# A transformer layer with FP4 feed-forward on eight cores: VectorE's last pass on x placed in the second hidden group, its transposes placed inside a down projection

## The chip, the cores and the metric

The kernel runs on one Trainium2 chip, on all 8 cores at once. Each core takes one of the 8 sequences of the batch and does the whole layer for it; nothing passes between cores. A core has five engines that run their own instruction streams and wait for each other by semaphores: TensorE (matrix products and transposes, PE in the rows), VectorE (DVE), ScalarE (ACT), GpSimd (POOL), and SyncE (SP), which only issues transfers here. The metric is device time in microseconds of the slowest core; lower is better.

## The reference

For each sequence of 2048 rows by 1024 columns: layer norm, attention with 16 heads of 64, rotary embedding and a causal mask, and the input added; then layer norm, the feed-forward part below, and its input added.

```python
def fp4_quant_dequant(x):
...
    xb = x.reshape(shape[:-1] + (shape[-1] // BLOCK, BLOCK))
    scale = jnp.max(jnp.abs(xb), axis=-1, keepdims=True) / 6.0
    scale = jnp.maximum(scale, jnp.float32(1e-12))
    xn = xb / scale
    idx = jnp.searchsorted(_MID, jnp.abs(xn))
    q = _GRID[idx] * jnp.sign(xn) * scale
    return q.reshape(shape)

def fp4_linear(x, w):
    xq = fp4_quant_dequant(x)
    wq = fp4_quant_dequant(w)
    return jnp.einsum('bsk,nk->bsn', xq, wq)

gate = fp4_linear(x, w_gate)
y = fp4_linear(x, w_up)
h = jax.nn.silu(gate) * y
return fp4_linear(h, w_down)
```

The gate and up products go from 1024 to 2816 columns, the down projection back. So both the normed input x and the hidden h are quantized in blocks of 16, row by row, while the kernel runs; the weights too, once.

## The kernel before

The kernel has two parts. In the first, up to about 720 us, it does the attention and, in the gaps of VectorE and ScalarE, quantizes and transposes the three feed-forward weights. Then come the output projection and the second layer norm's statistics. The second part is the feed-forward stage, the loop over `q` at L1454, with all weights in SBUF as bf16. Its unit is a tile `t` of 128 rows, 16 of them, and each tile has three groups `i` of hidden columns (`GR`): 1024, 1024 and 768 wide, so `q = 3t + i` runs over 48 groups. I call them group 0, 1 and 2.

For a group, the engines do this in turn:

- TensorE makes gate and up products in two chunks (`gate_up`, L1303; the matmuls are at L1318), reading x's transposed quantized rows `xqT`.
- ScalarE evicts them from PSUM as `h_u` (with silu, L1340) and `h_y` (L1345).
- VectorE multiplies the two (L1349) and quantizes the result in six steps: the block maximum (`q_reduce`, L300); a guard by GpSimd (`q_guard`, L306); the reciprocal (L312); the multiplication by it (`q_mul`, L317); then ScalarE takes magnitudes (`q_abs`, L322); then VectorE adds (`q_add`, L330), subtracts (`q_sub`, L335) and multiplies by the block scale into bf16 (`q_out`, L340, the last pass). The result is `hqb`.
- TensorE transposes `hqb` (`h_transpose`, L1285), ScalarE copies the transposes out of PSUM as `hqT` (L1291), and TensorE does the down projection of that group two groups later (`down`, L1362): 16 matmuls for a group of 1024, 12 for the one of 768. After group 2 of a tile VectorE adds the sum to the tile's rows (`residual`, L1379) and SyncE issues the output's transfer.

x goes through the same quantization, one tile ahead and spread over groups. For tile `t+2`, in tile `t`: ScalarE subtracts the mean at the end of group 1 (`sub_mean`, L1262), and in group 2 VectorE, GpSimd and ScalarE go from the block maximum to the magnitudes. For tile `t+1`, in group 0 of tile `t`, VectorE adds (L330), subtracts (L335) and makes the last pass (L340) into `xqb1`. The buffers `xu` and `xy`, the block scales `small[3]` and `xqb1` serve all tiles from the third on, which is why `sub_mean` waits for the last pass of the tile ahead (`xq_v`). In group 2 TensorE transposes `xqb1` (`x_transpose`, L1297), and ScalarE copies the result into one of two `xqT` buffers.

The order on each engine is the order in which this code calls the helpers: every engine runs its instructions strictly as listed, and waits where a listed semaphore value isn't reached. There is no scheduler in this stage. The first two tiles' x is quantized ahead of the loop.

Of the kernel before, what the change touches and what calls it, by code (L numbers as in the profile page):

```python
# [14 lines left out]
S, D, H = 2048, 1024, 16  # L15
NT = S // 128
# [75 lines left out]
def build_nc():  # L92
# [33 lines left out]
    def at(name, off, shape, dtype):  # L126
        return nc.alloc_sbuf_tensor_at(name, shape, dtype, offset=BASE + off)

    def mksem(name):
        return Sem(root.enter_context(nc.semaphore(name)))  # L130

    def mksems(name, n):
        return [mksem(f"{name}{i}") for i in range(n)]

    sPE, sACT, sDVE, sPOOL = (mksem(n) for n in ("sPE", "sACT", "sDVE",
                                                 "sPOOL"))
# [30 lines left out]
    def misc(name, shape, dtype, size):  # L167
# [64 lines left out]
          for i in range(2)]  # L232
# [25 lines left out]
    xqb1 = at("xqb1", OFF_B + 32768, [128, D], BF16)  # L258
# [3 lines left out]
           for i in range(2)]  # L262
    xqT = [at("xqT0", OFF_C + 8192, [128, KC, 128], BF16), xqT1]
    small = [[at(f"sm{i}_{n}", (OFF_C + 10240 + 512 * i if i < 3 else
                                OFF_E + 2048) + 256 * k, [128, 64], F32)
              for k, n in enumerate(("bm", "bmc"))] for i in range(4)]
# [15 lines left out]
    def pe(f, waits, cost=1.0):  # L282
        return sch.add("tensor", f, waits=waits, inc=sPE, cost=cost)
# [4 lines left out]
    def dve(f, waits, cost=1.2):  # L288
        return sch.add("vector", f, waits=waits, inc=sDVE, cost=cost)

    def blk(ap, F):
        return ap[:, 0:F].rearrange("p (b k) -> p b k", k=16)

    def bc16(tile, F):
        return tile.ap()[:, 0:F // 16].unsqueeze(2).broadcast_to(
            [128, F // 16, 16])


    def q_reduce(u, sm, F, waits):
        return dve((lambda v: v.tensor_reduce(  # L300
            sm[0][:, 0:F // 16], blk(u.ap(), F), AX.X, Alu.max,
            apply_absolute_value=True)), waits)

    def q_guard(sm, F, v1):
        nb = F // 16
        return sch.add("gpsimd", (lambda g: g.tensor_scalar(  # L306
            sm[1][:, 0:nb], sm[0][:, 0:nb], 6e-12, 1.0 / UNIT, Alu.max,
            Alu.mult)), waits=[(sDVE, v1)], inc=sPOOL, cost=0.4)

    def q_recip(sm, F, g2):  # L310
        nb = F // 16
        return dve((lambda v: v.reciprocal(sm[0][:, 0:nb], sm[1][:, 0:nb])),  # L312
                   [(sPOOL, g2)], cost=0.55)


    def q_mul(u, sm, F, v3):
        return dve((lambda v: v.tensor_tensor(  # L317
            blk(u.ap(), F), blk(u.ap(), F), bc16(sm[0], F), Alu.mult)),
            [(sDVE, v3)])
# [6 lines left out]
    def q_scale(u, y, sm, F, v3):  # L326
        return q_abs(u, y, F, q_mul(u, sm, F, v3))

    def q_add(u, y, F, a5):
        return dve((lambda v: v.scalar_tensor_tensor(  # L330
            u[:, 0:F], y[:, 0:F], MAGIC, u[:, 0:F], Alu.max, Alu.add)),
            [(sACT, a5)])

    def q_sub(u, y, F, v6):
        return dve((lambda v: v.scalar_tensor_tensor(  # L335
            y[:, 0:F], y[:, 0:F], MAGIC, u[:, 0:F], Alu.max, Alu.subtract)),
            [(sDVE, v6)])

    def q_out(y, sm, dst, F, v7, waits):
        return dve((lambda v: v.scalar_tensor_tensor(  # L340
            blk(dst.ap(), F), blk(y.ap(), F), NEG_SCALE, bc16(sm[1], F),
            Alu.mult, Alu.mult)), [(sDVE, v7)] + list(waits))
# [203 lines left out]
    with root, nc.Block() as block:  # L546
# [682 lines left out]
        xq_v = {}  # L1229
        xT_p = {}  # L1230
# [7 lines left out]
        d_p = {}  # L1238
# [11 lines left out]
        def xbuf(t):  # L1250
            return (xu0, xy0) if t < 2 else (xu, xy)
# [26 lines left out]
        def transposes(src, n, waits):  # L1278
            k = ctr["tr"] % 2
            ctr["tr"] += 1  # L1280

            def f(te):
                ins = None
                for j in range(n):
                    ins = te.transpose(psTs[k][:, j * 128:(j + 1) * 128],  # L1285
                                       src[:, j * 128:(j + 1) * 128], idn[:])
                return ins
            return k, pe(f, list(waits) + [(sACT, ps_free[k])])

        def untranspose(k, p, dst, n, waits):  # L1290
            a = act((lambda c: c.copy(  # L1291
                dst.ap().rearrange("p c f -> p (c f)")[:, 0:n * 128],
                psTs[k][:, 0:n * 128])), [(sPE, p)] + list(waits))
            ps_free[k] = a
            return a

        def x_transpose(t, waits=()):  # L1297
            k, xT_p[t] = transposes(xqb0 if t == 0 else xqb1, KC,
                                    [(sDVE, xq_v[t])] + list(waits))
            w = [(sPE, gu_p[t - 2])] if t >= 2 else []  # L1300
            xT_a[t] = untranspose(k, xT_p[t], xqT[t % 2], KC, w)
# [48 lines left out]
                h_u[hs][:, 0:gn], h_u[hs][:, 0:gn], h_y[hs][:, 0:gn],  # L1350
                Alu.mult)), [(sACT, u_free[k])])

        def down(q):
            t, i = divmod(q, 3)
            g0, gn = GR[i]

            def f(te):
                ins = None
                for jj in range(gn // 128):
                    j = g0 // 128 + jj  # L1360
                    for nh in range(2):
                        ins = te.matmul(  # L1362
                            psO[:, nh * 512:(nh + 1) * 512],
                            hqT[q % 2].ap()[:, jj, :],
                            wdT.ap()[:, 4 * nh:4 * nh + 4, j, :],
                            start=(j == 0), stop=(j == NJ - 1),
                            skip_group_check=True)
                return ins
            w = [(sACT, hT_a[q])]
            if q == 0:  # L1370
                w += [(sWD[j], wd_ld[j]) for j in range(3)]
                w.append((sDVE, res1[15]))
            if i == 0 and t >= 1:
                w.append((sDVE, res_v[t - 1]))
            d_p[q] = pe(f, w)

        def residual(t):
            r = t % 4
            res_v[t] = dve((lambda v: v.tensor_tensor(  # L1379
                x_t[r][:], x_t[r][:], psO[:], Alu.add)),  # L1380
                [(sPE, d_p[3 * t + 2])])
            out_st[t] = dma("sync", sFO[r], out_v[:, t, :], x_t[r][:],
                            [(sDVE, res_v[t])])
            if t + 4 < NT:
                load_xf(t + 4)
# [56 lines left out]
        def h_transpose(q):  # L1442
            n = GR[q % 3][1] // 128
            k, hT_p[q] = transposes(hqb[q % 2], n, [(sDVE, hq_v[q])])
            w = [(sPE, d_p[q - 2])] if q >= 2 else []
            hT_a[q] = untranspose(k, hT_p[q], hqT[q % 2], n, w)
# [7 lines left out]
        for q in range(NQ + 2):  # L1454
            t, i = divmod(q, 3)
            nxt = 2 <= t + 1 < NT
            if q < NQ:
                vh = gate_up(q)
                if i == 2 and t + 1 < NT:
                    x_transpose(t + 1)  # L1460
            if q >= 2:
                down(q - 2)

            if i == 1 and q <= NQ:
                h_transpose(q - 1)
            if q < NQ:
                u, y, sm = h_u[q % NH], h_y[q % NH], small[q % NH]
                F = GR[i][1]
                g3 = q_guard(sm, F, q_reduce(u, sm, F, [(sDVE, vh)]))

                if i == 0 and nxt:
                    xs = xbuf(t + 1)
                    v6 = q_add(*xs, D, ax5)
                if i == 1 and q >= 2:
                    residual(t - 1)
                if i == 2 and t + 2 < NT:
                    xs = xbuf(t + 2)
                    gx = q_guard(small[3], D, q_reduce(
                        xs[0], small[3], D, [(sACT, ax[t + 2])]))
                v4 = q_mul(u, sm, F, q_recip(sm, F, g3))  # L1480
                a5 = q_abs(u, y, F, v4)
            elif i == 1:
                residual(t - 1)
            if i != 1 and 1 <= q <= NQ:
                h_transpose(q - 1)
            if q < NQ:

                if i == 0 and nxt:
                    v7 = q_sub(*xs, D, v6)
                if i == 2 and t + 2 < NT:  # L1490
                    ax5 = q_scale(*xs, small[3], D,
                                  q_recip(small[3], D, gx))
                w = [(sPE, hT_p[q - 2])] if q >= 2 else []
                v8 = q_sub(u, y, F, q_add(u, y, F, a5))
                hq_v[q] = q_out(y, sm, hqb[q % 2], F, v8, w)
                if i == 0 and nxt:
                    xq_v[t + 1] = q_out(xs[1], small[3], xqb1, D, v7,
                                        [(sPE, xT_p[t])])
                if i == 1 and t + 2 < NT:
                    sub_mean(t + 2, [(sPE, wo_done)])  # L1500

# [93 lines left out]
```

How the kernel before makes its waits and increments, by code:

```python
                def f(ctx):  # L77
                    seen = {}
                    for waits, emit, inc, amt in steps:
                        for sem, val in waits:
                            if val > 0 and seen.get(sem, 0) < val:
                                ctx.wait_ge(sem.h, val)
                                seen[sem] = val
                        ins = emit(ctx)
                        if inc is not None:
                            ins.then_inc(inc.h, amt)
# [1415 lines left out]
        def final_wait(c):  # L1502
            for r in range(3):
                c.wait_ge(sFO[r].h, sFO[r].n)
            return c.wait_ge(sFO[3].h, sFO[3].n)
```

## Time and profile before

| | us |
|---|---|
| median of three runs | 1262.16 |
| the three runs | 1259.91, 1262.16, 1290.05 |
| profiled execution, its own time | 1270.63 |
| its span on the slowest core (core 4) | 1268.7 |
| spans of the eight cores | 1240.1 to 1268.7 |
| busy: TensorE, VectorE | 1075.4 (85%), 1010.6 (80%) |
| busy: ScalarE, GpSimd | 765.5 (60%), 142.0 (11%) |

The span runs from the first to the last instruction of a core. A row of a timeline has the start in us from the span's start, the duration in us, the engine, the line, the operation, what it writes and reads, and the shape; in brackets how long the engine was idle ahead of it and what released it. Instructions of one kind that follow each other are one row (x8). On VectorE and ScalarE a row's duration reaches past the start of an independent next one, so pitches are read from start to start. A matmul row's end is modelled, and overlaps the next start. All rows are of core 4.

### The profile page before, as it was taken

To read this page: it belongs to the slowest core of one execution; us is meant where nothing else is said; L and a number is where in the kernel's file an instruction comes from. 1 tells how busy PE (TensorE), PEld (TensorE's weight loads), DVE (VectorE), ACT (ScalarE), POOL (GpSimd) and SP (SyncE) were. 2 spreads that over 40 slices of the span, in tenths; PEclk is the share of its full clock that TensorE was granted. 3 is DMA by queue.
4 is the path that set the end of the run, shared out by engine and by line. 5 is a ranking of instruction groups with operands and counts; after the bars stand their busy time and mean duration, and the time that the engine had idled before them with its cause. 6 is when DMAs were issued, how large, how long until landed. Compare 5 with 4: busy or idle time off the path is not lost.

```text
span 1268.7 us, 18197 instructions; the slowest of 8 cores (1240.1 to 1268.7 us)
## 1 busy us (share of the span) xinstructions
PE 1075.4 (85%) x6112; PEld 451.4 (36%) x6112; DVE 1010.6 (80%) x1067; ACT 765.5 (60%) x1000; POOL 142.0 (11%) x229
## 2 busy tenths in 40 slices
PE   1898888988988788875799379999999999999996
PEld 0342223333322232221233135444444444444443
DVE  4597887678896989996874478889988888888875
ACT  3577878887887888886754454444444444444442
POOL 1001110111111020212310000000000000000000
PEclk9899999999998999997899679999999999999999
DMA  8947666757678584658899610000000000000000
GB/s 215 257 103 156 148 138 142 161 137 167 136 168 175 114 169 114 163 134 225 186 221 194 267 46 33 22 30 34 26 25 34 34 34 34 34 34 35 17 17 34
DMA packets 110747, 139.94 MB, mean 110 GB/s; under 512 B 77536, under 2 KB 81856, under 8 KB 109760
## 3 DMA queue, kind: packets, MB, share of 16 engines
q1 hardware_dynamic: 99248, 105.09, 32.8%
q0 software_dynamic: 9680, 27.40, 10.7%
q10 hardware_dynamic: 1728, 6.29, 1.7%
q8 instruction: 50, 0.82, 0.3%
q14 instruction: 41, 0.34, 0.1%
HBM read 96.29 MB, written 27.13 MB: 97 GB/s over the span
## 4 chain that ended last, share of the span: by engine, by line
DVE 32%; PE 23%; issue 16%; ACT 12%; DMA 12%; POOL 3%; SPq 1%; DVEq 1%; ACTq 0%; POOLq 0%
PE ps L689 5%; PE ps L977 5%; DVE h_u L317 4%; DVE h_u L1349 4%; DMA dn<-den 3%; PE ps L1318 3%; PE ps L933 3%; DVE sm_bm L300 3%; DVE h_u L330 3%; DVE h_y L335 3%; ACT h_y L322 2%; ACT PT L959 2%; PE ps L660 2%; DMA qx<-wd 2%; DVE qx L330 2%
## 5 line engine op out<-in xcount | busy, mean ns | idle before, releaser
L959 ACT ACTIVATE PT<-ps,nb 128x1024 bf16<-128x1024 f32 (+1 forms) x320 | 302.3, 992 | 13.3 <-PE ps L933 6.6
L322 ACT ACTIVATE h_y<-h_u 128x1024 f32<-128x1024 f32 (+1 forms) x48 | 47.3, 986 | 246.3 <-DVE h_u L317 246.3
L1318 PE MATMUL ps<-wgT,xqT 128*128 128x512 bf16 (+1 forms) x768 | 172.2, 368 | 6.3 <-ACT h_u L1340 4.7
L1318 PE MATMUL ps<-wuT,xqT 128*128 128x512 bf16 (+1 forms) x768 | 169.5, 364 | 0.0
L933 PE MATMUL ps<-qk 64*128 64x512 bf16 (+3 forms) x640 | 118.2, 361 | 59.2 <-ACT PT L959 34.4
L1362 PE MATMUL ps<-wdT,hqT 128*128 128x512 bf16 x704 | 161.1, 381 | 6.3 <-ACT hqT L1291 6.3
L689 PE MATMUL ps<-xlT,wqk 128*128 128x512 bf16 x512 | 128.8, 397 | 25.4 <-ACT PT L959 24.2
L977 PE MATMUL ps<-PT,vat 128*64 128x512 bf16 (+3 forms) x640 | 122.6, 380 | 1.6 <-ACT PT L959 1.2
L977 PE MATMUL ps<-PT,ones 128*64 128x512 bf16 (+3 forms) x640 | 115.4, 358 | 0.0
L1318 PEld LDWEIGHTS ps<-wuT,xqT 128*128 128x128 bf16 x768 | 75.9, 99 | 79.0 <-issue 3.7
L1318 PEld LDWEIGHTS ps<-wgT,xqT 128*128 128x128 bf16 x768 | 74.0, 99 | 78.2 <-issue 11.0
L330 DVE SCALAR_TENSOR_TENSOR qx<-qy,qx 128x1024 f32<-128x1024 f32 (+1 forms) x68 | 80.6, 1186 | 26.1 <-ACT qy L322 26.0
L933 PEld LDWEIGHTS ps<-qk 64*128 64x128 bf16 x640 | 35.4, 93 | 183.3 <-issue 182.2
L1362 PEld LDWEIGHTS ps<-wdT,hqT 128*128 128x128 bf16 x704 | 68.5, 98 | 86.4 <-issue 8.5
L306 POOL TENSOR_SCALAR qs_bmc<-qs_bm 128x64 f32<-128x64 f32 (+1 forms) x68 | 51.8, 761 | 384.8 <-DVE qs_bm L300 335.9
L306 POOL TENSOR_SCALAR sm_bmc<-sm_bm 128x64 f32<-128x64 f32 (+1 forms) x64 | 38.1, 595 | 505.2 <-DVE sm_bm L300 505.2
L340 DVE SCALAR_TENSOR_TENSOR qq<-qy,qs_bmc 128x1024 bf16<-128x1024 f32 (+1 forms) x68 | 80.1, 1179 | 14.4 <-DMA wgT<-qq 10.9
L300 DVE TENSOR_REDUCE qs_bm<-qx 128x64 f32<-128x1024 f32 (+1 forms) x68 | 80.1, 1178 | 12.5 <-DMA qx<-wd 7.5
L1143 PE MATMUL ps<-wo_b,vat 128*128 128x512 bf16 x256 | 64.4, 397 | 24.1 <-DVE x_t L1161 21.3
L322 ACT ACTIVATE qy<-qx 128x1024 f32<-128x1024 f32 (+1 forms) x68 | 70.5, 1037 | 23.6 <-DVE qx L317 23.4
L317 DVE TENSOR_TENSOR qx<-qx,qs_bm 128x1024 f32<-128x1024 f32 (+1 forms) x68 | 80.9, 1189 | 4.2
L335 DVE SCALAR_TENSOR_TENSOR qy<-qy,qx 128x1024 f32<-128x1024 f32 (+1 forms) x68 | 80.5, 1185 | 3.3
(91 smaller groups left out, 1511.3 us busy)
## 6 DMA issues: line engine op xcount, KB each, us to landing
qx<-wu SPq DMA_DIRECT2D x22, 512.0 KB, 3.7
qx<-wg SPq DMA_DIRECT2D x22, 512.0 KB, 4.3
x_a<-x SPq DMA_DIRECT2D x16, 512.0 KB, 17.1
qx<-wd SPq DMA_DIRECT2D x16, 512.0 KB, 5.2
x_t<-x POOLq DMA_DIRECT2D x16, 512.0 KB, 11.7
out<-x_t SPq DMA_DIRECT2D x16, 512.0 KB, 2.6
sw<-qk SPq DMA_DIRECT2D x56, 128.0 KB, 2.7
rb<-rscr POOLq DMA_DIRECT2D x28, 256.0 KB, 5.2
```

The lines of the kernel that those rows point to most:

```text
L300: return dve((lambda v: v.tensor_reduce(sm[0][:, 0:F // 16], blk(u.ap(), F), AX.X, Alu.max, apply_absolute_value=True)), waits)
L306: return sch.add("gpsimd", (lambda g: g.tensor_scalar(sm[1][:, 0:nb], sm[0][:, 0:nb], 6e-12, 1.0 / UNIT, Alu.max, Alu.mult)), waits=[(sDVE ...
L317: return dve((lambda v: v.tensor_tensor(blk(u.ap(), F), blk(u.ap(), F), bc16(sm[0], F), Alu.mult)), [(sDVE, v3)])
L322: return act((lambda c: c.activation(y[:, 0:F], u[:, 0:F], AFT.Abs, scale=2.0 ** 22)), [(sDVE, v4)] + list(y_free))
L330: return dve((lambda v: v.scalar_tensor_tensor(u[:, 0:F], y[:, 0:F], MAGIC, u[:, 0:F], Alu.max, Alu.add)), [(sACT, a5)])
L335: return dve((lambda v: v.scalar_tensor_tensor(y[:, 0:F], y[:, 0:F], MAGIC, u[:, 0:F], Alu.max, Alu.subtract)), [(sDVE, v6)])
L689: ins = te.matmul(PS[k].ap()[:, 0:512], wqk[p % 2].ap()[:, kc, which * 128:which * 128 + 128], xlT.ap()[:, kc, tb * 512:(tb + 1) * 512], s ...
L933: ins = te.matmul(PS[k].ap()[:, 512 * h + o:512 * h + 512], q[r, 1, kc * 128:(kc + 1) * 128], q[r, 0, qb * 512 + o:(qb + 1) * 512], start= ...
L959: exp_a[n] = act((lambda c: c.activation(PT[j].ap()[:, :, o:512], sc[:, :, o:512], AFT.Exp, bias=nb12.ap(), scale=0.125)), ws, cost=0.31 + ...
L977: ins = te.matmul(od[64 * h:64 * h + 64, dst + o:dst + 512], lhs, PT[j].ap()[:, h, o:512], start=(kc == 0), stop=(kc == 4 * qb + 3), skip_ ...
L1318: ins = te.matmul(bank[:, 0:cn], xqT[t % 2].ap()[:, kc, :], w.ap()[:, n0:n1, kc, :], start=(kc == 0), stop=(kc == KC - 1))
L1362: ins = te.matmul(psO[:, nh * 512:(nh + 1) * 512], hqT[q % 2].ap()[:, jj, :], wdT.ap()[:, 4 * nh:4 * nh + 4, j, :], start=(j == 0), stop=( ...
```

## The change

Two things move, and nothing is added or taken away. VectorE's last pass on x for the next tile was issued at the end of group 0, behind the group's own last pass; now it is issued in group 1, between the call of the magnitudes and the addition. The transposes of that x were issued in group 2 between the gate and up products and the down projection; now `down` takes a function that it calls after half of its columns, and the transposes are issued there.

```diff
-        def down(q):
+        def down(q, between=None):
             t, i = divmod(q, 3)
             g0, gn = GR[i]
 
-            def f(te):
+            def f(te, j0, j1):
                 ins = None
-                for jj in range(gn // 128):
+                for jj in range(j0, j1):
                     j = g0 // 128 + jj
                     for nh in range(2):
                         ins = te.matmul(
...
-            d_p[q] = pe(f, w)
+            n, m = gn // 128, gn // 256 if between else 0
+            if between:
+                pe(lambda te: f(te, 0, m), w)
+                between()
+                w = []
+            d_p[q] = pe(lambda te: f(te, m, n), w)
...
             if q < NQ:
                 vh = gate_up(q)
-                if i == 2 and t + 1 < NT:
-                    x_transpose(t + 1)
             if q >= 2:
-                down(q - 2)
+                down(q - 2, (lambda: x_transpose(t + 1))
+                     if i == 2 and t + 1 < NT else None)
...
                 if i == 0 and nxt:
                     v7 = q_sub(*xs, D, v6)
+                if i == 1 and nxt:
+                    xq_v[t + 1] = q_out(xs[1], small[3], xqb1, D, v7,
+                                        [(sPE, xT_p[t])])
                 if i == 2 and t + 2 < NT:
                     ax5 = q_scale(*xs, small[3], D,
                                   q_recip(small[3], D, gx))
                 w = [(sPE, hT_p[q - 2])] if q >= 2 else []
                 v8 = q_sub(u, y, F, q_add(u, y, F, a5))
                 hq_v[q] = q_out(y, sm, hqb[q % 2], F, v8, w)
-                if i == 0 and nxt:
-                    xq_v[t + 1] = q_out(xs[1], small[3], xqb1, D, v7,
-                                        [(sPE, xT_p[t])])
```

VectorE's order, from group 0's last passes to group 1's addition, in the kernel before (`hqb` is the quantized hidden group, `xqb` the quantized x, `x_t` the rows of the residual add):

```order
 L340 SCALAR_TENSOR_TENSOR hqb_140<-h_y_129,sm_bmc 128x1024
-L340 SCALAR_TENSOR_TENSOR xqb_138<-xy,sm_bmc 128x1024
-L1349 TENSOR_TENSOR h_u_127<-h_u_127,h_y_130 128x1024
-L300 TENSOR_REDUCE sm_bm<-h_u_127 128x64
-L1379 TENSOR_TENSOR x_t_116<-x_t_116,ps 128x1024
-L312 RECIPROCAL sm_bm<-sm_bmc 128x64
-L317 TENSOR_TENSOR h_u_127<-h_u_127,sm_bm 128x1024
```

and the same place in the changed kernel:

```order
+L1349 TENSOR_TENSOR h_u_127<-h_u_127,h_y_130 128x1024
+L300 TENSOR_REDUCE sm_bm<-h_u_127 128x64
+L1384 TENSOR_TENSOR x_t_116<-x_t_116,ps 128x1024
+L312 RECIPROCAL sm_bm<-sm_bmc 128x64
+L317 TENSOR_TENSOR h_u_127<-h_u_127,sm_bm 128x1024
+L340 SCALAR_TENSOR_TENSOR xqb_138<-xy,sm_bmc 128x1024
 L330 SCALAR_TENSOR_TENSOR h_u_127<-h_y_130,h_u_127 128x1024
```

One row moved: the last pass on x stood directly behind the hidden group's, and stands between group 1's multiplication and its addition. (L1384 is the residual add under its new line number.)

On TensorE, group 2 of a tile, the difference of the two orders, from the last gate and up chunk to the next hidden transposes:

```order
 L1318 MATMUL ps<-wgT,xqT_143 128x256 x8
 L1318 MATMUL ps<-wuT,xqT_143 128x256 x8
+L1362 MATMUL ps<-wdT,hqT_141 128x512 x8
 L1285 MATMUL ps<-idn_b,xqb_138 128x128 x8
-L1362 MATMUL ps<-wdT,hqT_141 128x512 x16
+L1362 MATMUL ps<-wdT,hqT_141 128x512 x8
 L1285 MATMUL ps<-idn_b,hqb_140 128x128 x8
```

The eight transposes of x stood ahead of the 16 down matmuls and stand between the first and the second eight. The rows of ScalarE, GpSimd and SyncE read the same in both orders, in the same sequence.

## Rows read from the trace of the kernel before

**Rows 1.** Timeline of VectorE in one tile: start, duration, line, operation, idle before.

```profile
1039.28 1.22 DVE L335 SCALAR_TENSOR_TENSOR xy<-xy,xu 128x1024 f32<-128x1024 f32 x1
...
1040.62 1.23 DVE L330 SCALAR_TENSOR_TENSOR h_u<-h_y,h_u 128x1024 f32<-128x1024 f32 x1
...
1044.49 1.22 DVE L340 SCALAR_TENSOR_TENSOR xqb<-xy,sm_bmc 128x1024 bf16<-128x1024 f32 x1
...
1045.63 1.22 DVE L1349 TENSOR_TENSOR h_u<-h_u,h_y 128x1024 f32<-128x1024 f32 x1
...
1048.09 1.21 DVE L1379 TENSOR_TENSOR x_t<-x_t,ps 128x1024 f32<-128x1024 f32 x1
...
1049.87 1.23 DVE L317 TENSOR_TENSOR h_u<-h_u,sm_bm 128x1024 f32<-128x1024 f32 x1
...
1052.34 1.23 DVE L330 SCALAR_TENSOR_TENSOR h_u<-h_y,h_u 128x1024 f32<-128x1024 f32 x1 [1.25 <-ACT h_y L322]
...
1055.00 1.23 DVE L340 SCALAR_TENSOR_TENSOR hqb<-h_y,sm_bmc 128x1024 bf16<-128x1024 f32 x1
```

**Rows 2.** Timeline of VectorE: residual adds of other tiles.

```profile
786.53 1.21 DVE L1379 TENSOR_TENSOR x_t<-x_t,ps 128x1024 f32<-128x1024 f32 x1
...
1080.73 1.21 DVE L1379 TENSOR_TENSOR x_t<-x_t,ps 128x1024 f32<-128x1024 f32 x1
...
1211.31 1.21 DVE L1379 TENSOR_TENSOR x_t<-x_t,ps 128x1024 f32<-128x1024 f32 x1
```

**Rows 3.** Table by stretch: length; busy PE, PEld, DVE, ACT, POOL; clock; DMA share, GB/s.

```profile
1033.40:1066.05 32.65, 30.51 (x171) 15.25 (x170) 28.90 (x28) 15.08 (x21) 2.48 (x4) 1.00 0.09 33
```

**Rows 4.** List of waits, 820 to 1200: us together, times, longest.

```profile
PE ps L1285 <- DVE hqb L340: 24.4, 22, 1.9
```

**Rows 5.** Timeline of TensorE: tile 1, then the tile of rows 1.

```profile
794.82 0.61 PE L1285 MATMUL ps<-idn_b,hqb 128*128 128x128 bf16 x8 [1.01 <-DVE hqb L340]
...
1041.77 2.75 PE L1362 MATMUL ps<-wdT,hqT 128*128 128x512 bf16 x12
...
1044.72 0.61 PE L1285 MATMUL ps<-idn_b,hqb 128*128 128x128 bf16 x8 [0.20 <-DVE hqb L340]
...
1050.37 0.61 PE L1285 MATMUL ps<-idn_b,xqb 128*128 128x128 bf16 x8
...
1050.81 3.62 PE L1362 MATMUL ps<-wdT,hqT 128*128 128x512 bf16 x16
...
1056.38 0.61 PE L1285 MATMUL ps<-idn_b,hqb 128*128 128x128 bf16 x8 [1.95 <-DVE hqb L340]
...
1056.82 1.89 PE L1318 MATMUL ps<-wgT,xqT 128*128 128x512 bf16 x8
```

**Rows 6.** Timeline of ScalarE in the tile of rows 1.

```profile
1039.46 1.06 ACT L322 ACTIVATE h_y<-h_u 128x1024 f32<-128x1024 f32 x1 [6.15 <-DVE h_u L317]
...
1042.83 0.70 ACT L1345 ACTIVATE h_y<-ps,rstd_all 128x512 f32<-128x512 f32 x1
...
1051.19 1.06 ACT L322 ACTIVATE h_y<-h_u 128x1024 f32<-128x1024 f32 x1 [4.75 <-DVE h_u L317]
...
1052.15 1.14 ACT L1262 ACTIVATE xu<-x_t,negm_all 128x1024 f32<-128x1024 f32 x1
...
1055.04 1.02 ACT L1291 COPY xqT<-ps 128x1024 bf16<-128x1024 bf16 x1
```

**Rows 7.** Instructions writing the quantized x: ns shortest, median, longest; first, last start us.

```profile
L340 DVE SCALAR_TENSOR_TENSOR xqb<-xy,sm_bmc x16: 1218/1218/1227, 720.1 to 1207.7; 128x1024 bf16<-128x1024 f32 x16
```

**Rows 8.** Timeline of TensorE where its clock is low.

```profile
990.69 0.61 PE L1285 MATMUL ps<-idn_b,hqb 128*128 128x128 bf16 x8 [1.94 <-DVE hqb L340]
...
991.13 2.89 PE L1318 MATMUL ps<-wgT,xqT 128*128 128x512 bf16 x8
...
993.81 2.62 PE L1318 MATMUL ps<-wuT,xqT 128*128 128x512 bf16 x8
```

**Rows 9.** Table by stretch, one microsecond of rows 8.

```profile
993.00:994.00 1.00, 1.00 (x4) 0.42 (x3) 0.95 (x2) 0.00 (x0) 0.25 (x1) 0.50 0.00 0
```

## The prediction

> **What bounds the kernel now.** I read the feed-forward stage first, since the change lies only there, as a table by stretch and then as the timeline of one tile on each engine. One tile of 128 rows is the unit: the same VectorE instruction, the residual add, recurs at 1048.09 and at 1080.73, 32.64 us later, and from 786.53 to 1211.31 there are 13 such steps, 32.68 us each [rows 1, 2]. In one of them TensorE is busy for 30.51 us and VectorE for 28.90 [rows 3]. By busy time TensorE looks like the bound. The reader should see that it isn't: in the list of waits TensorE waits 22 times, 24.4 us together in 380 us, for one thing, `hqb`, the quantized hidden rows that VectorE writes [rows 4]. In the tile I follow these are 0.20 us ahead of group 0's transposes and 1.95 us ahead of group 1's [rows 5], and 30.51 + 0.20 + 1.95 is 32.66, the tile. So TensorE has 2.15 us to spare and follows VectorE.
>
> VectorE on its side is idle for 32.65 - 28.90 = 3.75 us of the tile by the table. The largest single piece is 1.25 us in group 1: the multiplication `h_u` ends at 1049.87 + 1.23 = 1051.10, ScalarE makes the magnitudes from 1051.19 to 1052.25, and only then can the addition start, at 1052.34 [rows 1, 6]. In group 0 the same place is filled: the subtraction of x (`xy`) runs from 1039.28 to 1040.50 beside ScalarE's magnitudes, which end at 1040.52, and the addition starts at 1040.62 [rows 1, 6]. VectorE's order of work, with that hole in it, sets the tile.
>
> **The change, step by step.** First, VectorE's last pass on x leaves the end of group 0. It stands there at 1044.49, and the next instruction starts at 1045.63: 1.14 us of pitch (it lasts 1.22, but an independent successor overlaps its end) [rows 1]. Removed: 1.14 us, on the path.
>
> Second, the same instruction enters group 1's hole. In the old clock it would start 1.14 us after the multiplication, the same pitch, at 1051.01, and end at 1052.23. The addition can start 1.14 after it, at 1052.15, and waits for ScalarE until 1052.34 anyway. Added: nothing; what hides it is the 1.06 us of ScalarE's magnitudes. Group 0 is the proof: with a 1.22 us instruction in the hole the addition starts 0.10 us behind ScalarE's end, with an empty hole 0.09 [rows 1, 6]. Without that cover it would cost its full 1.14 and the change would be worth nothing; these are the bounds, 0 and 1.14, and I take 0 because group 0 is the same pattern.
>
> Third, what the earlier group 1 needs, all times now counted from an unmoved `hqb` of group 0. Its first product, at 1044.49, needs ScalarE's eviction, done at 1042.83 + 0.70 = 1043.53; the residual add, at 1046.95, needs the down projection that ends at 1041.77 + 2.75 = 1044.52 [rows 5, 6]. Neither waits. Group 1's `hqb` starts at 1053.86 instead of 1055.00, and TensorE's transposes of it at 1055.24 instead of 1056.38. The down projection ahead of them ends at 1050.81 + 3.62 = 1054.43, so of the 1.95 us of waiting 0.81 stays: TensorE doesn't become the bound. Over the tile: 32.64 - 1.14 = 31.50 against its 30.51.
>
> Fourth, x's transposes move behind the first half of the down projection. A matmul of it takes (3.62 - 2.75)/4 = 0.22 us (16 against 12 of them), so a half is 1.74 us; the first half starts where the transposes started, 1050.37, and they follow at 1052.11 [rows 5]. Their input is ready at 1051.09 (multiplication 1048.73, last pass from 1049.87, 1.22 long): no wait, 1.0 us in hand. At their old place, 1050.37, TensorE would have waited some 0.8 us, just the 0.81 that stays. The sum of TensorE's work is the same; the move itself is worth nothing and costs nothing, with bounds of 0 and 0.8 us.
>
> Fifth, ScalarE. Its mean subtraction for tile t+2 waits for that last pass, which has become late: in the new clock it could start at 1052.15 - 1.14 = 1051.01, and starts at about 1051.18. Behind it are queued group 2's four evictions and the copy of x's transposes out of PSUM, all 0.17 us later. The copy then ends at 1055.04 - 1.14 + 0.17 + 1.02 = 1055.09, and the next tile's first matmul, which reads it, is due at 1056.82 - 1.14 = 1055.68 [rows 5, 6]: 0.59 us in hand. No order on the SyncE and GpSimd queues changes, so the output's DMAs only come 1.14 us earlier with the residual add.
>
> **Sum.** Of 16 last passes on x two lie ahead of the tile loop, so 14 move, the last of them at 1207.7 [rows 7]: 14 x 1.14 = 16.0 us. Two small deductions. In tile 1 TensorE's wait is 1.01 us and not 1.95, as it comes late from the start of the stage [rows 5]: 0.13 of the 1.14 is lost. And where TensorE's clock falls, it has less to spare: at 991.13 two groups of 8 matmuls took 2.68 and 2.46 us, where 8 x 0.22 = 1.74 is usual, at a granted clock of 0.50, the lower level [rows 8, 9]. That is 1.66 us lost, which now meets 1.0 us of slack instead of 2.15; up to 0.7 comes through. I take 0.5 for both. Together -15.5 us. The profiled execution took 1270.63 us (span 1268.7), which gives 1255.1; it lay 8.5 above the median of the runs, 1262.16, and from that median the forecast is **1246.6 us**, -1.2%.
>
> **A rule against it.** The drop at 991.13 came right behind a wait of TensorE and eight transposes [rows 8]. In the tile I follow eight transposes take 0.44 us from their start to that of the next matmul, 1050.37 to 1050.81, 55 ns for 128 columns, which is the upper of the clock's two levels, 2.4 GHz; the granted clock is 1.00 over the whole tile [rows 3, 5]. The Trainium skill, "TensorE: Matmul & The Clock Gate", section "Part 4: PE-mode transpose", says that the fast clock doesn't engage for transposes. By it eight of them amid the down projection would run at 1.2 GHz and could leave the second half there. The rows differ, and by them the sum stands; what a drop behind them would cost is the last rival. By the rows alone I expect no more drops than before, since the long wait ahead of such a drop shrinks from 1.95 to 0.81.
>
> **The rivals.**
> 1. *TensorE takes over* (or ScalarE's copy of x comes late). For it: TensorE's margin is 1.0 us in a tile, the copy's 0.59. Against it: both margins are of the size of the gain, in rows that repeat to 0.01 us. If half of the gain is lost so: 14 x 0.57 = 8, 1254.
> 2. *The hole isn't free, or x's last pass is made up elsewhere*: the change doesn't do what it says. It would need the addition to slip by 1.14; group 0 speaks against it. 1262, no change.
> 3. *Faster by far.* Over 2% needs 25 us, 1.8 us a tile. TensorE's 2.15 us would allow it, but VectorE would have to lose another 0.66 us, and its other waits (for evictions, for GpSimd) aren't touched. About 1236, from a favourable set of runs at best.
> 4. *Slower: TensorE's clock falls oftener*, at x's transposes amid the down projection. Price by the rows: 1.66 us of TensorE's time per drop. It decides from the point where 30.51 + 1.66 n passes 32.65, n = 1.3 drops in a tile; with two in each, 33.83 us, 14 x 1.2 = 17 us more, 1279. For it: the drop at 991.13 stands behind transposes. Against it: one such drop in the stretch of 14 tiles (the mean step, 32.68 against 32.64, leaves no room for many).
>
> **How the numbers follow.** Forecast as worked out, 13 to 16 us gained: 0.80. TensorE or the copy takes part of it: 0.08. No change: 0.06. Far faster: 0.04. Slower by the clock: 0.02. The lowest run lies 2.3 us below the median and the profiled one 8.5 above it, so the forecast with its scatter and the first rival give 1240 to 1257 as the range; it leaves out nearly all of rivals 2 to 4. Two per cent, about what a measurement of this kernel can tell from no change, is 25 us: faster than 1237 has 0.05 (rival 3 and scatter), slower than 1287 has 0.02, within it 0.93.
>
> **What would show it.** In the changed profile: the residual add every 31.50 us; VectorE's addition `h_u` in group 1 without the 1.25 us ahead of it, and starting some 0.1 us behind ScalarE's magnitudes; TensorE's wait for group 1's `hqb` near 0.8, that for group 0's still near 0.2; no wait ahead of x's transposes; the mean subtraction about 0.2 us behind the magnitudes. The forecast is wrong if x's last pass or the magnitudes last longer when side by side, if the step stays at 32.6 with a new wait on VectorE, or if stretches at the lower clock turn up in most tiles.

## The result, and the profile after

| | before | after |
|---|---|---|
| median, us | 1262.21 (4 runs, 1259.91 to 1290.05) | 1246.89 (4 runs, 1242.58 to 1249.29) |
| profiled execution, its own time, us | 1270.63 | 1242.58 |
| its span on the slowest core, us | 1268.7 (core 4) | 1241.0 (core 5) |

The ratio of after to before is 0.9882, with a 95% interval of 0.9853 to 0.9912: 1.2% faster, 15.3 us by the medians. The run of 1290.05 us lies 2.4% above the fastest and is left out of the ratio, which compares fast runs alone. The forecast was 1246.6, with a range of 1240 to 1257 and 0.93 on a change within 2%.

The same views as before, now of the changed kernel's slowest core, core 5. First VectorE in one tile, with the residual adds of this and three other tiles (start, duration, line, operation, idle before):

```profile
772.65 1.21 DVE L1384 TENSOR_TENSOR x_t<-x_t,ps 128x1024 f32<-128x1024 f32 x1
...
1024.70 1.21 DVE L1384 TENSOR_TENSOR x_t<-x_t,ps 128x1024 f32<-128x1024 f32 x1
...
1026.48 1.22 DVE L317 TENSOR_TENSOR h_u<-h_u,sm_bm 128x1024 f32<-128x1024 f32 x1
1027.62 1.22 DVE L340 SCALAR_TENSOR_TENSOR xqb<-xy,sm_bmc 128x1024 bf16<-128x1024 f32 x1
...
1028.96 1.23 DVE L330 SCALAR_TENSOR_TENSOR h_u<-h_y,h_u 128x1024 f32<-128x1024 f32 x1
...
1056.21 1.21 DVE L1384 TENSOR_TENSOR x_t<-x_t,ps 128x1024 f32<-128x1024 f32 x1
...
1182.38 1.21 DVE L1384 TENSOR_TENSOR x_t<-x_t,ps 128x1024 f32<-128x1024 f32 x1
```

The residual add recurs after 31.51 us (1024.70 to 1056.21), where it took 32.64 [rows 1, 2]. The 13 steps from the first to the fourteenth take 409.73 us, where they took 424.78: 15.05 us less. The row with 1.25 us of idle time ahead of it, group 1's addition [rows 1], has lost its bracket: x's last pass fills the place, and the addition starts 0.10 us behind the end of ScalarE's magnitudes, from 0.09. The magnitudes are the first row of ScalarE's timeline:

```profile
1027.80 1.06 ACT L322 ACTIVATE h_y<-h_u 128x1024 f32<-128x1024 f32 x1 [3.61 <-DVE h_u L317]
1028.93 1.15 ACT L1262 ACTIVATE xu<-x_t,negm_all 128x1024 f32<-128x1024 f32 x1
...
1031.84 1.02 ACT L1291 COPY xqT<-ps 128x1024 bf16<-128x1024 bf16 x1
```

The magnitudes last 1.06 us beside the last pass, as without it [rows 6]. The mean subtraction starts 1.13 us behind their start, where it was 0.96 [rows 6]: the 0.17 us that it now waits for the last pass. TensorE in the same tile:

```profile
1022.47 0.61 PE L1285 MATMUL ps<-idn_b,hqb 128*128 128x128 bf16 x8 [0.19 <-DVE hqb L340]
...
1028.11 1.89 PE L1362 MATMUL ps<-wdT,hqT 128*128 128x512 bf16 x8
1029.84 0.61 PE L1285 MATMUL ps<-idn_b,xqb 128*128 128x128 bf16 x8
1030.29 1.89 PE L1362 MATMUL ps<-wdT,hqT 128*128 128x512 bf16 x8
1032.99 0.61 PE L1285 MATMUL ps<-idn_b,hqb 128*128 128x128 bf16 x8 [0.81 <-DVE hqb L340]
1033.43 1.89 PE L1318 MATMUL ps<-wgT,xqT 128*128 128x512 bf16 x8
```

x's transposes follow the first half of the down projection without a wait. The wait ahead of group 1's hidden transposes is 0.81 us, from 1.95, and that ahead of group 0's 0.19, from 0.20 [rows 5]. The copy of x ends at 1032.86, 0.57 us ahead of the matmul that reads it, at 1033.43. The list of waits over 340 us and the table of one tile say the same of the stage:

```profile
PE ps L1285 <- DVE hqb L340: 11.2, 22, 0.8
```

```profile
1011.15:1042.65 31.50, 30.50 (x172) 15.26 (x170) 28.89 (x28) 15.19 (x21) 2.48 (x4) 1.00 0.10 34
```

TensorE's and VectorE's work in a tile are what they were, 30.50 and 28.89 us [rows 3]; the tile around them is 1.15 us shorter. The two profiled spans differ by 27.7 us, and not all of that is the change: the slowest core came to its first residual add at 786.53 before and at 772.65 after. On the eight cores that point lies between 756 and 787 before, and between 753 and 773 after, and the change takes only 1.14 us out of VectorE's order ahead of it. So the medians, not the two spans, carry the result.

### The profile page after: what moved, and what is told of

Read it like the earlier page. It is cut to its first block, busy times and chain, and to the rows that moved or that the text cites. A ratio compares the mean times of both kernels' runs of the same rounds, so it can differ in the third digit from the quotient of the medians.

```text
span 1241.0 us, 18210 instructions; the slowest of 8 cores (1221.2 to 1241.0 us)
## 1 busy us (share of the span) xinstructions
PE 1066.9 (86%) x6112; PEld 448.4 (36%) x6112; DVE 1010.5 (81%) x1067; ACT 766.1 (62%) x1000; POOL 141.1 (11%) x229
## 4 chain that ended last, share of the span: by engine, by line
DVE 36%; issue 18%; PE 16%; ACT 12%; DMA 12%; POOL 4%; SPq 1%; DVEq 1%; ACTq 0%; POOLq 0%
DVE h_u L317 4%; DVE h_u L1349 4%; DVE sm_bm L300 4%; PE ps L977 3%; DMA dn<-den 3%; PE ps L689 3%; DVE h_y L335 3%; DVE h_u L330 3%; ACT h_y L322 3%; DVE qs_bm L300 2%; DVE qx L330 2%; PE ps L933 2%; PE ps L660 2%; DVE sm_bm L312 2%; POOL qs_bmc L306 2%
## 5 line engine op out<-in xcount | busy, mean ns | idle before, releaser
L1362 PE MATMUL ps<-wdT,hqT 128*128 128x512 bf16 x704 | 164.8, 383 | 6.3 <-ACT hqT L1291 6.3
L689 PE MATMUL ps<-xlT,wqk 128*128 128x512 bf16 x512 | 124.6, 387 | 27.0 <-ACT PT L959 25.8
L689 PEld LDWEIGHTS ps<-xlT,wqk 128*128 128x128 bf16 x512 | 46.0, 99 | 95.9 <-issue 52.0
```

The source lines that it names most:

```text
L689: ins = te.matmul(PS[k].ap()[:, 0:512], wqk[p % 2].ap()[:, kc, which * 128:which * 128 + 128], xlT.ap()[:, kc, tb * 512:(tb + 1) * 512], s ...
L1362: ins = te.matmul(psO[:, nh * 512:(nh + 1) * 512], hqT[q % 2].ap()[:, jj, :], wdT.ap()[:, 4 * nh:4 * nh + 4, j, :], start=(j == 0), stop=( ...
```

## The experiments

All kernels from here on have one thing besides their own edit: where the kernel moves a quantized weight block by a transposing transfer, they copy it as it is. So the weights' layout is left out of what they compute. The transfers lie in the attention part; the feed-forward stage keeps its instructions. Line numbers are one or two higher.

```diff
-            return ctx.dma_start_transpose(out=out, in_=in_)
+            return ctx.dma_start(
+                out=out, in_=in_.rearrange("p (c f) -> p c f", f=128))
```

What can be compared among them is the step of the residual add, read on each of the eight cores, and the totals of those that were run side by side. The table has them all; a lengthened tile is a step at least 0.3 us longer than its neighbours, on one core and not on all, among 8 x 13 steps (104) from the first to the fourteenth residual add. One step is longer on every core and isn't counted: the twelfth, 31.63 us, in the kernels with a step of 31.50, and the seventh, 31.26, in the last one.

| kernel | undisturbed step, us | TensorE's waits in a tile, us | lengthened tiles | total as a share of that of the kernel before, run beside it |
|---|---|---|---|---|
| before | 32.64 | 1.95, 0.20 | 8 | |
| after | 31.50 | 0.81, 0.19 | 0 | 0.9882 (0.9853 to 0.9912) |
| before, plain copies | 32.64 | 1.94, 0.19 | 9 | 0.9864 (0.9762 to 0.9966) |
| after, plain copies | 31.50 | as after | 0 | 0.9706 (0.9652 to 0.9760) |
| last pass alone | 31.50 | 0.70 ahead of x's, 0.20 | 0 | 0.9713 (0.9668 to 0.9759) |
| transposes alone | 32.64 | 1.94, 0.19 | 15 | 0.9829 (0.9779 to 0.9879) |
| last pass uncovered | 32.63 | 1.94, 0.19 | 3 | one run, 1244.28 us |
| 8 more transposes | 31.50 | 0.36, 0.18 | 0 | one run, 1230.19 us |
| 24 more transposes | 31.50 to 31.53 | none | 0 | one run, 1229.51 us |
| before, 16 more transposes | 32.63 | 1.04, 0.18 | 0 | one run, 1244.35 us |
| after, plain copies, again | 31.50 | as after | 0 | 0.9745 (0.9715 to 0.9776) |
| x's magnitudes later | 30.91 | 0.57 | 0 | 0.9674 (0.9645 to 0.9703) |

### The two kernels with plain copies

> The kernel before, except that each quantized block of a feed-forward weight is copied by a plain transfer where it was transposed by the transfer: the weights' layout is left out of the computation, and everything in the feed-forward stage keeps its instructions, shapes and order. It is the base of the runs that follow. Every theory: step of the residual add 32.64 us as in the kernel before, waits of 1.95 and 0.20 us on TensorE, 1.25 us on VectorE in group 1. The attention part, where the transfers lie, may be shorter or longer by a few tens of us, so its total says nothing about the change.

> The changed kernel with the same plain copies of the weights (their layout is left out). Every theory: step 31.50 us, waits of 0.81 and 0.19 us on TensorE; total 15 to 16 us less than the base with plain copies, if the exchange leaves the feed-forward stage as it was.

The exchange leaves the stage as it was: 32.64 and 31.50 us, and TensorE's waits in the base, ahead of group 1's hidden transposes, are the old ones:

```profile
1028.44 0.61 PE L1286 MATMUL ps<-idn_b,hqb 128*128 128x128 bf16 x8 [1.94 <-DVE hqb L341]
```

The base's total is 1.4% below that of the kernel before: its first residual add comes at 748 to 759 us on the eight cores, from 756 to 787, so it is the part ahead of the stage that is shorter. From base to changed kernel the ratio falls from 0.9864 to 0.9706, 1.6%. The base's own interval is 2% wide, so this agrees with the 1.2% of the change and can't tell more.

### The last pass alone

```diff
                 if i == 2 and t + 1 < NT:
+                    x_transpose(t + 1)
             if q >= 2:
-                down(q - 2, (lambda: x_transpose(t + 1))
-                     if i == 2 and t + 1 < NT else None)
+                down(q - 2)
```

(against the changed kernel, so that only the last pass is moved.)

> With plain copies of the weights (their layout is left out). Only the last pass on x is moved into group 1; x's transposes stay ahead of the down projection. Theory A (VectorE's order sets the tile, the last pass is free in the gap, TensorE has slack): step 31.50 us, as in the changed kernel. TensorE now waits ahead of x's transposes, by the changed trace from 1028.11 (where the down projection starts there) until the last pass is done at 1028.84, so 0.7 to 0.9 us, and this eats the 0.81 us wait ahead of group 1's hidden transposes, which falls to 0 to 0.1. Total as the changed kernel with plain copies, within 2 us. Theory B (the transposes' move carries part of the gain): TensorE comes late, step 31.7 to 32.3, total 3 to 11 us above it.

VectorE's residual adds, and TensorE from x's transposes on:

```profile
982.33 1.21 DVE L1385 TENSOR_TENSOR x_t<-x_t,ps 128x1024 f32<-128x1024 f32 x1
...
1013.84 1.21 DVE L1385 TENSOR_TENSOR x_t<-x_t,ps 128x1024 f32<-128x1024 f32 x1
```

```profile
1018.12 0.61 PE L1286 MATMUL ps<-idn_b,xqb 128*128 128x128 bf16 x8 [0.70 <-DVE xqb L341]
1018.56 3.62 PE L1363 MATMUL ps<-wdT,hqT 128*128 128x512 bf16 x16
1022.12 0.61 PE L1286 MATMUL ps<-idn_b,hqb 128*128 128x128 bf16 x8
```

The step is 31.51 us and the total the changed kernel's (0.9713 against 0.9706). TensorE waits 0.70 us, now ahead of x's transposes, and no longer ahead of group 1's hidden ones: the wait has moved, as theory A has it. Theory B, by which the step would be 31.7 us or more, falls.

### The transposes alone

```diff
-                if i == 1 and nxt:
-                    xq_v[t + 1] = q_out(xs[1], small[3], xqb1, D, v7,
-                                        [(sPE, xT_p[t])])
...
                 hq_v[q] = q_out(y, sm, hqb[q % 2], F, v8, w)
+                if i == 0 and nxt:
+                    xq_v[t + 1] = q_out(xs[1], small[3], xqb1, D, v7,
+                                        [(sPE, xT_p[t])])
```

> With plain copies of the weights (their layout is left out). Only x's transposes are moved into the middle of the down projection; the last pass on x stays at the end of group 0. Theory A: VectorE's order is as before, step 32.64 us with 1.25 us of idle time ahead of group 1's addition and 1.95 us of waiting ahead of group 1's hidden transposes; total as the base with plain copies. Theory B: part of the gain shows, step 32.3 or less, total 5 us or more below the base. Theory C (transposes amid matmuls pull TensorE's clock down): stretches at the lower clock in more tiles than before, where 9 were seen on the eight cores between 800 and 1200 us; mean step above 32.75.

The step is 32.64 us, TensorE waits as in the kernel before, and the total (0.9829) lies within the base's interval. So this half of the change is worth nothing by itself, and theory B falls. Theory C isn't settled by the count alone: 15 lengthened tiles, in one execution, against 8 in the kernel before (the expectation's ninth lies behind the fourteenth residual add) and 9 in its form with plain copies. The place speaks against it. By tables of one microsecond a row, on every core of all twelve profiles, there are 35 stretches at the lower level between the first and the fourteenth residual add, one in each of the 35 lengthened tiles and none in another. Each begins within 2 us behind the start of its tile's group 1 hidden transposes, so behind the wait, and none at x's transposes. One on core 4 of this run:

```profile
949.35 0.61 PE L1286 MATMUL ps<-idn_b,xqb 128*128 128x128 bf16 x8
949.80 1.89 PE L1363 MATMUL ps<-wdT,hqT 128*128 128x512 bf16 x8
953.64 0.61 PE L1286 MATMUL ps<-idn_b,hqb 128*128 128x128 bf16 x8 [1.95 <-DVE hqb L341]
954.08 2.76 PE L1319 MATMUL ps<-wgT,xqT 128*128 128x512 bf16 x8
```

```profile
955.00:956.00 1.00, 1.00 (x4) 0.39 (x3) 1.00 (x2) 0.00 (x0) 0.37 (x1) 0.50 0.00 0
```

### The last pass without cover

```diff
                 if i == 1 and q >= 2:
                     residual(t - 1)
+                if i == 1 and nxt:
+                    xq_v[t + 1] = q_out(xs[1], small[3], xqb1, D, v7,
+                                        [(sPE, xT_p[t])])
```

(and taken from its place behind the magnitudes.)

> With plain copies of the weights (their layout is left out). As the changed kernel, but the last pass on x stands between group 1's residual add and its reciprocal, so it has left group 0 but is not beside ScalarE's magnitudes. Theory A (the cover is what makes it free): the gap of 1.25 us ahead of group 1's addition is back, the pass costs its 1.14 us, step 32.64 us. Theory B (it is enough that the pass no longer stands behind group 0's last pass): step 31.50.

VectorE in this kernel:

```profile
1018.37 1.21 DVE L1385 TENSOR_TENSOR x_t<-x_t,ps 128x1024 f32<-128x1024 f32 x1
1019.50 1.22 DVE L341 SCALAR_TENSOR_TENSOR xqb<-xy,sm_bmc 128x1024 bf16<-128x1024 f32 x1
1020.64 0.54 DVE L313 RECIPROCAL sm_bm<-sm_bmc 128x64 f32<-128x64 f32 x1
1021.28 1.22 DVE L318 TENSOR_TENSOR h_u<-h_u,sm_bm 128x1024 f32<-128x1024 f32 x1
1023.76 1.23 DVE L331 SCALAR_TENSOR_TENSOR h_u<-h_y,h_u 128x1024 f32<-128x1024 f32 x1 [1.25 <-ACT h_y L323]
...
1051.01 1.21 DVE L1385 TENSOR_TENSOR x_t<-x_t,ps 128x1024 f32<-128x1024 f32 x1
```

The 1.25 us are back, and the step is 32.64 us (1018.37 to 1051.01): the same work in the same group, moved by two instructions, is worth the whole 1.13 us. So leaving group 0 isn't enough: what makes the last pass free is the cover of ScalarE's magnitudes.

### How much room TensorE has

```diff
-                for j in range(n):
+                for j in [j for _ in range(reps) for j in range(n)]:
```

(with `reps` 2 or 4 for x's transposes from tile 2 on, else 1.)

> With plain copies of the weights (their layout is left out). As the changed kernel, with x's eight transposes done twice in place, from tile 2 on: 0.44 us more of TensorE's work in each tile. If TensorE has about 1.0 us to spare in a tile (waits of 0.81 and 0.19): step still 31.50, wait ahead of group 1's hidden transposes 0.37. If TensorE is already the bound: step 31.9.

> With plain copies of the weights (their layout is left out). As the changed kernel, with x's eight transposes done four times in place: 1.32 us more of TensorE's work in each tile. If TensorE has 1.0 us to spare: its waits for hidden rows are gone and it sets the step, 30.51 + 1.32 = 31.83 us. If it has no slack: 32.8. If it has more than it looks: 31.50.

TensorE with x's transposes done twice:

```profile
1017.89 1.06 PE L1286 MATMUL ps<-idn_b,xqb 128*128 128x128 bf16 x16
1018.78 1.89 PE L1364 MATMUL ps<-wdT,hqT 128*128 128x512 bf16 x8
1021.04 0.61 PE L1286 MATMUL ps<-idn_b,hqb 128*128 128x128 bf16 x8 [0.36 <-DVE hqb L341]
```

and four times, with two residual adds of VectorE:

```profile
1017.45 1.95 PE L1286 MATMUL ps<-idn_b,xqb 128*128 128x128 bf16 x32
1019.24 1.89 PE L1364 MATMUL ps<-wdT,hqT 128*128 128x512 bf16 x8
1020.96 0.61 PE L1286 MATMUL ps<-idn_b,hqb 128*128 128x128 bf16 x8
```

```profile
1011.42 1.21 DVE L1386 TENSOR_TENSOR x_t<-x_t,ps 128x1024 f32<-128x1024 f32 x1
...
1042.92 1.21 DVE L1386 TENSOR_TENSOR x_t<-x_t,ps 128x1024 f32<-128x1024 f32 x1
```

Eight more cost nothing, as expected (0.36 us of waiting left). With 24 more, TensorE would be the bound at 31.83 us if its room were the 1.0 us that the trace shows as waits. Its waits for hidden rows are indeed gone, but the step is still 31.50, the expectation's third case (31.51 to 31.53 as a mean over 13 steps, by core, where it is 31.51 to 31.52 in the changed kernel). From the first of 32 transposes to the next matmul it takes 1.79 us, where eight take 0.45 (1029.84 to 1030.29 in the changed kernel): 1.34 us more work fitted into waits that the trace showed as 0.81 and 0.19. So TensorE's need in the changed kernel is about 31.50 - 1.34 = 30.16 us, not 30.5. An end of a matmul row is modelled, and lies some 0.17 us behind the point from which the next could follow: 16 matmuls from 1050.81, with a pitch of 0.216 (8 in 1.73 us, 1028.11 to 1029.84 in the changed kernel), could be followed from 1054.27 on, where the row ends at 1054.43 [rows 5]. Two waits that read 0.17 us too small each are the 0.34 that the 1.00 us of waits lacks to 1.34. In the one step behind these 13, where VectorE has no x left to prepare, the 24 more do cost: 31.03 to 31.09 us, where both kernels take 29.85.

The 32 transposes take 56 ns each, and the table by stretch has their clock at the upper level (1.00, ahead of the DMA share):

```profile
1017.50:1019.20 1.70, 1.70 (x33) 1.70 (x32) 1.60 (x2) 1.18 (x3) 0.00 (x0) 1.00 0.32 125
```

The Trainium skill, "TensorE: Matmul & The Clock Gate", section "Part 4: PE-mode transpose", says that the fast clock doesn't engage for transposes. These rows, of transposes amid matmuls, don't agree with it.

### Where the low clock came from

> The base with plain copies of the weights (their layout is left out), with x's eight transposes done three times in place: 0.88 us more of TensorE's work in each tile, so the wait ahead of group 1's hidden transposes falls from 1.95 to about 1.07 us, while VectorE's order, and by theory A the step of 32.64 us, stay. It asks where TensorE's lower clock in this stage comes from: on the eight cores 8 tiles were lengthened by it in the kernel before, 9 in the base with plain copies, 15 with the transposes alone moved, none in the three kernels with the last pass moved. If the length of TensorE's wait makes it: none or nearly none here. If the length of the step does: again 8 to 15.

```profile
1024.36 1.50 PE L1286 MATMUL ps<-idn_b,xqb 128*128 128x128 bf16 x24
1025.70 3.62 PE L1364 MATMUL ps<-wdT,hqT 128*128 128x512 bf16 x16
1030.36 0.61 PE L1286 MATMUL ps<-idn_b,hqb 128*128 128x128 bf16 x8 [1.04 <-DVE hqb L341]
```

The edit is that of the last two, with `reps` 3, on the base. The wait is 1.04 us, the step still 32.63, and no tile on any core is lengthened. So it is not the length of the step: with the old step and a shorter wait the low clock is gone. In the eight profiles with waits of 1.04 us and less there were none at all, and 3 to 15 in each of the four with waits of 1.9 us (before, its form with plain copies, the transposes alone, the last pass uncovered). Each count is of one execution. The edit shortens the wait and gives TensorE more to do, both at once, and no run tells the two apart; why some tiles are hit and the others not stays open too.

How a fall reaches the step, the tile of rows 8 shows, in the kernel before:

```profile
1000.77 1.23 DVE L1349 TENSOR_TENSOR h_u<-h_u,h_y 128x1024 f32<-128x1024 f32 x1 [0.90 <-ACT h_y L1345]
```

TensorE's up product comes late for ScalarE's last eviction of the next tile's group 0, and VectorE's product waits for that 0.90 us, where it waits 0.50 in an undisturbed tile. In all 35 lengthened tiles this wait is some 0.90 us, or 1.18 in the twelfth step, and the step is longer by 0.40 us, or 0.68. In the step behind the fourteenth residual add, where VectorE has no x to prepare, a fall costs more: 31.54 us on core 1 of the kernel before, where 29.85 is usual.

### A shorter order for VectorE

After the change VectorE waits 0.51 us in each tile for ScalarE's last eviction of group 0, ahead of which ScalarE makes x's magnitudes. In the changed kernel the product that waits is this row:

```profile
1042.68 1.23 DVE L1349 TENSOR_TENSOR h_u<-h_u,h_y 128x1024 f32<-128x1024 f32 x1 [0.51 <-ACT h_y L1345]
```

This kernel puts the magnitudes behind the evictions.

```diff
             if q < NQ:
                 vh = gate_up(q)
+                if i == 0 and nxt:
+                    ax5 = q_abs(*xbuf(t + 1), D, vx)
...
-                    ax5 = q_scale(*xs, small[3], D,
-                                  q_recip(small[3], D, gx))
+                    vx = q_mul(xs[0], small[3], D,
+                               q_recip(small[3], D, gx))
```

> The changed kernel with plain copies of the weights (their layout is left out), once more, as the neighbour of the next run: step 31.51 us, total 1231 as the first time.

> With plain copies of the weights (their layout is left out). As the changed kernel, but ScalarE makes x's magnitudes behind the four evictions of the next tile's group 0 and no longer ahead of them. In the changed kernel VectorE waits 0.51 us for the last of these evictions, which ends at 1011.07 there; with the magnitudes (a pitch of 0.96 us) behind, TensorE's last up product, ending near 1008.99, sets it, and the product of gate and up can follow VectorE's last pass at once, 0.60 us earlier. Theory A (VectorE's order still sets the tile, TensorE needs 30.16 us by the run with 24 more transposes): step 30.90 us, total 8 us below the neighbour, TensorE's wait for group 0's hidden rows gone and that for group 1's near 0.4. Theory B (the shorter chain is eaten by TensorE, which comes late in group 0 already): step 31.3 to 31.5, total less than 3 us below. Theory C (x's addition in group 0 now waits for the later magnitudes): a new wait on VectorE ahead of it, step 31.5 or more.

ScalarE's last eviction and x's magnitudes behind it, then VectorE's last pass of group 2 and the product of group 0, and TensorE's wait ahead of group 1's hidden transposes, with two residual adds:

```profile
1020.76 0.71 ACT L1346 ACTIVATE h_y<-ps,rstd_all 128x512 f32<-128x512 f32 x1
1021.33 1.08 ACT L323 ACTIVATE xy<-xu 128x1024 f32<-128x1024 f32 x1
```

```profile
1004.70 1.21 DVE L1385 TENSOR_TENSOR x_t<-x_t,ps 128x1024 f32<-128x1024 f32 x1
...
1021.21 0.96 DVE L341 SCALAR_TENSOR_TENSOR hqb<-h_y,sm_bmc 128x768 bf16<-128x768 f32 x1 [0.17 <-DVE h_y L336]
1022.08 1.22 DVE L1350 TENSOR_TENSOR h_u<-h_u,h_y 128x1024 f32<-128x1024 f32 x1
...
1035.60 1.21 DVE L1385 TENSOR_TENSOR x_t<-x_t,ps 128x1024 f32<-128x1024 f32 x1
```

```profile
1012.99 0.61 PE L1286 MATMUL ps<-idn_b,hqb 128*128 128x128 bf16 x8 [0.57 <-DVE hqb L341]
```

The product follows the last pass without a wait, and the step is 30.90 us, theory A's number. The total goes from 0.9745 to 0.9674 of the kernel before, medians of 1229.03 and 1219.67 us: 9.4 us, where 8 were expected and the 13 steps of the two profiles give 7.5. TensorE's wait in group 0 is gone and that in group 1 is 0.57, where 0.4 was expected. One step of the 13, the same on every core, is 0.35 us longer, with VectorE held 0.46 us between a product and its block maximum; its cause is open. The version beats both kernels in their form with plain copies; in the form with the weights' real layout it was not run.

## Why the prediction was right, point by point

- *TensorE follows VectorE, though it is busier.* Right. Work added to TensorE, up to 1.34 us a tile, lengthens the 13 steps by 0.02 us at most; work moved within VectorE's order by two places costs or saves 1.13.
- *Removed from group 0: 1.14 us.* Right: 32.64 to 31.50 us on every core, in all undisturbed steps but the twelfth (31.63).
- *Added in group 1: nothing, because ScalarE's magnitudes cover it.* Right, and the cover is the cause: without it, two instructions earlier, the step is 32.64.
- *What group 1 needs, and TensorE's wait of 0.81.* Right to the hundredth.
- *The move of the transposes is worth nothing, with 0.8 us the most that it saves TensorE.* Right: alone it changes no step, and without it TensorE waits 0.70 us there instead of 0.81 later. It keeps TensorE's room in one place; no run showed a use for that.
- *ScalarE 0.17 us late, and 0.59 us in hand for the copy of x.* Right: 0.17 and 0.57.
- *The deductions, 0.5 us.* Wrong in kind, too small to matter. In tile 1 nothing is lost (the first step is 31.50 to 31.52 on all cores): TensorE's room was read too small, 1.0 us a tile by the trace where 1.34 fits in, and with 0.17 us added tile 1's wait of 1.01 is more than the 1.14 taken. The other deduction took the wrong path. It let a fall of the clock, 1.66 us lost, pass only so far as it exceeds TensorE's own waits, 2.15 us before and 1.0 after, so that none of it would have come through before. In the kernel before it does, through ScalarE's eviction: 0.40 us of each fall in the 13 steps, or 0.68. So one fall in a tile isn't free, as the fourth rival's sum takes it to be (there it decides from 1.3 falls on). What a fall costs in the changed kernel no run showed, as there was none; that gives back the 0.4 us of core 4's one lengthened tile.
- *Sum.* -15.5 us forecast, -15.3 by the medians. 13 steps give 15.05 by the two profiles, of which 0.4 is that one lengthened tile, and the fourteenth last pass lies ahead of the first residual add. The interval of the ratio is some 3.7 us to each side, so that the two numbers agree to 0.2 us is luck; the step is what bears the account out.
- *The rivals.* None of the four came. The slower one, a clock that falls oftener at x's transposes, isn't seen in the changed kernel (0 of 104 steps) or with 32 transposes there.

## What to carry to other kernels

Where an engine does a chain with one step on another engine, such a step can leave a hole in its order, and independent work of up to the hole's length is free there: the same instruction two places earlier cost its full 1.13 us. To see which engine sets a loop, look at who waits for whom, not at busy time: the engine at 93% waited here, and the one at 89% set the step. Then check with the rows whether the follower has room for the whole gain, before counting it.

## What the runs showed of the hardware

Idle time of TensorE ahead of a wait reads too small in the trace, by some 0.17 us for each wait, since a matmul row's end is modelled: waits of 0.81 and 0.19 us took in 1.34 us of extra work. In this stage TensorE's clock fell to its lower level in 3 to 15 of 104 steps in the four profiles with a wait of 1.9 us in each tile, and in none of the eight whose waits were 1.04 us or less, one of them at the old step. Each fall began within 2 us behind the start of the transposes that follow that wait. One cost TensorE 1.66 us [rows 8], and each of the 35 between the first and the fourteenth residual add lengthened the step by 0.40 us, or 0.68 in the twelfth, as it reached VectorE through ScalarE's evictions.
